# Decay differences computed on VectorE and ScalarE instead of TensorE, in a Mamba-2 and FFN layer

## The chip, the cores and the metric

One Trainium2 chip, one core. The metric is the device time of one execution in microseconds. Each kernel's time is the median of several executions; the profile comes from one further execution.

## The reference: what is computed

The input is x, (2, 512, 512): two sequences of 512 tokens. It is layer-normalized, and the output is x plus a Mamba-2 block plus a small FFN block (a dense projection and a low-rank mix with a clamped ratio of norms). The Mamba-2 block, cut to what matters:

```
proj = xn @ in_proj_w.T                      # gate 8192, conv input 8192 + 2*8*128, dt 128
gate, hBC, dt = split(proj)
hBC = silu(causal_conv4(hBC) + conv_b)       # 4 taps for each channel
hs, B, C = split(hBC)                        # 128 heads of 64; 8 groups of 128 states
dt = softplus(dt + dt_bias);  X = hs * dt;  A_dt = -exp(A_log) * dt
A_cs = cumsum(A_dt) within a chunk of 128 tokens
L[l, s] = exp(A_cs[l] - A_cs[s]) for s <= l  # the decay, per head and chunk
Y_diag = ((C @ B.T) * L) @ X
Y_off  = (C @ states carried from earlier chunks) * exp(A_cs)
y = (Y_diag + Y_off + D * hs) * silu(gate);  group-wise RMS norm;  @ out_proj_w.T
```

All data are fp32. The products of the projections are formed from high and low halves (three matmuls for each product).

## The kernel before

All loops are unrolled, and every engine has its instructions in an order written by hand, tied together by semaphores. There are four stages, each a block of its own.

Stage one: layer norm, the FFN, dt and the cumulative sums of A_dt. The sums, turned so that heads lie on partitions (csT), are cut by VectorE into three bf16 pieces (L416 to L422) and written to DRAM; their exponentials (grow) are written too. Stage two: the 8 groups of B and C: projection, convolution, silu; it ends with the first tile's projections. Stage four: RMS norm and output projection.

Stage three is the largest: 64 tiles of two heads (128 channels). A tile t has two halves b, the two sequences of 512 tokens. With n = t + 1, one turn of the loop works on tile n - 1's scan and on tile n's projections. The orders in one turn are:

- TensorE: fill(n, 0, b) (the projection that gives hs, both halves, into proj_bank); states; segs(n-1, 1); fill(n, 1, b) (the gate's projection, into the same proj_bank); outputs for both halves (L841, L845); turn_hs (L809, transposes); segs(n, 0). Segs (L820) are four bf16 matmuls for each half that form the differences A_cs[l] - A_cs[s] of both heads in PSUM from the three pieces.
- VectorE: skip for two halves (L972, D * hs + y, for tile n-2); scale_hs for two halves (L940, xd = hs * dt, waits for the transposes); mix for b=0 (L949, em * cb); conv for both halves (L535, three instructions each); carry for both halves (L963); mix for b=1.
- ScalarE: split_hi of the next weights (L158); tap_next for two halves (L527, first convolution tap); first_state for two halves (L884); exps(n-1, 1) (L876 absolute value in PSUM, L878 exp into em); silu of hs (L548) and gate (L897); a load of the exp table (L901); exps(n, 0).
- GpSimd: decay for two halves (L1012, xw = xd * to_end, waits for xd); gating for two halves (L1029, tile n-2); scale_c for two halves (L1021, cg); split_lo of the next weights (L162, waits for split_hi); take_tile (L552), a copy of the tile's 8 parameters.
- The DMA queue on SyncE: stores of the gated tile, the segment rows, the growth rows (broadcast to all partitions), the next weight pair.

The tile outputs of half b wait for mix(b), carry(b) and cg(b). The transposes wait for the silu of hs, and so for conv. The next tile's decay matmuls wait until the exponentials have read the shared PSUM banks.

Of the kernel before, what the change touches and what calls it, by code (L numbers as in the profile page):

```python
# [19 lines left out]
F32 = mybir.dt.float32  # L20
F32R = mybir.dt.float32r
BF16 = mybir.dt.bfloat16
# [40 lines left out]
def layer_kernel(nc, x, w_pairs, w_dt, params, dt_bias, a_log, norm_w, w_out,  # L63
                 f_w, f_b, f_a, f_bm, f_p, out):
    pieces_dram = nc.dram_tensor("cs_pieces", [HEADS, 3, T], BF16, kind="Internal").ap()
# [4 lines left out]
    with ExitStack() as top:  # L70
# [15 lines left out]
        ffn_stored, pieces_stored, grow_stored = sem("ffn_stored"), sem("pieces_stored"), sem("grow_stored")  # L86
# [32 lines left out]
        with ExitStack() as front:  # L119
# [10 lines left out]
            par_now = sb("par_now", [P, 2, 2, 8])  # L130
# [3 lines left out]
            seg_s = sb("seg_s", [P, 2, T], BF16)  # L134
            seg_l = sb("seg_l", [P, 2, 2, T], BF16)
            _, pb = alloc(front)
            bank = pb("bank", [P, 8, SEQ])
            proj_bank = bank[:, 0:2]
            consts, bc_par_ready = sem("consts"), sem("bc_par_ready")

            def take(pool, g, k):

                for z in range(2):
                    pool.tensor_copy(par_now[:, k, z], par[:, bass.ds((PAR_B if z else PAR_C) + g, 1)].rearrange("p a w -> p (a w)")).then_inc(bc_par_ready, 1)
# [28 lines left out]
            with ExitStack() as one:  # L173
# [3 lines left out]
                pieces = sb("pieces", [P, 3, T], BF16)  # L177
# [41 lines left out]
                decays, pieces_done, zx_done, grow_done = sem("decays"), sem("pieces_done"), sem("zx_done"), sem("grow_done")  # L219
                grow = sq.rearrange("p c h -> p (c h)")  # L220

# [4 lines left out]
                def _(sp):  # L226
# [17 lines left out]
                    sp.wait_ge(pieces_done, 3)  # L244
                    sp.dma_start(pieces_dram, pieces[:]).then_inc(pieces_stored, 16)
# [5 lines left out]
                def _(pool):  # L251
# [19 lines left out]
                    pool.memset(seg_s[:], 0.0).then_inc(consts, 1)  # L271
                    pool.memset(seg_l[:], 0.0).then_inc(consts, 1)
                    pool.wait_ge(consts, 2)
                    pool.memset(seg_s[0:9], 1.0)
                    pool.memset(seg_l[0:6, :, 1], -1.0)
                    pool.memset(seg_l[0:3, :, 0], -1.0).then_inc(consts, 1)
                    pool.wait_ge(consts, 3)
                    pool.memset(seg_l[0:3, :, 1], 0.0).then_inc(consts, 1)
                    pool.drain().then_inc(consts, 1)
                    pool.wait_ge(ffn_loaded, 96)  # L280
                    take(pool, 0, 0)
                    take(pool, 1, 1)
                    for c in range(TC):
# [1026 lines left out]
```

## Time and profile before

| | |
|---|---|
| median of 3 executions | 1704.06 us (1702.73 to 1704.11) |
| the profiled execution | 1702.81 us |
| its span, first to last instruction | 1701.1 us |
| TensorE busy | 1654.2 us, 97% |
| VectorE busy | 1277.8 us, 75% |
| ScalarE busy | 1026.6 us, 60% |
| GpSimd busy | 843.2 us, 50% |
| mean granted TensorE clock | 0.991 of full speed |

The busy shares are those of the span. Stage three runs from about 209 to 1328 us of the span. In the rows, PE is TensorE, PEld its weight loads, DVE is VectorE, ACT is ScalarE, POOL is GpSimd and SPq the DMA queue of SyncE. Where a row joins several instructions (x6), its duration is that from the first one's start to the last one's end. An instruction's start in the profile can lie ahead of the end of the one before it on the same engine.

### The profile page before, as it was taken

How to read it: one execution, taken by the hardware profiler on the slowest of the kernel's cores; microseconds unless marked ns; L12 is line 12 of the kernel's file. 1: busy time of each engine (PE TensorE's matmuls, PEld its weight loads, DVE VectorE, ACT ScalarE, POOL GpSimd, SP SyncE). 2: the span in 40 equal slices, each digit the busy share in tenths (PEclk: the TensorE clock that was granted, in tenths of full speed). 3: DMA queues.
4: the chain of work that ended last, by engine and by line, in shares of the span. 5: the costliest groups of instructions: out<-in, count | busy, mean ns of one | idle time of the engine just before them, and what ended most of it. 6: DMA issues, size and time to landing. Idle time of an engine off the chain costs nothing. (4 is left out here: it accounts for less than half of the span.)

```text
span 1701.1 us, 28755 instructions
## 1 busy us (share of the span) xinstructions
PE 1654.2 (97%) x10908; PEld 1399.3 (82%) x10908; DVE 1277.8 (75%) x2068; ACT 1026.6 (60%) x1424; POOL 843.2 (50%) x572
## 2 busy tenths in 40 slices
PE   5889999999999999999999999999998899999999
PEld 4678888888888888888888888888887688888887
DVE  5888767676767677676767777676767898888896
ACT  3454467666666767666666767666666454544442
POOL 3612267676767677676767667676766100000000
PEclk9899999999999999999999999999999899999999
DMA  3031133333333323233333323333234643333321
GB/s 133 1 115 41 38 105 121 95 115 102 105 116 101 120 95 120 95 116 105 103 118 102 120 95 116 99 111 110 101 120 149 239 170 129 121 124 147 149 99 50
DMA packets 92280, 187.63 MB, mean 110 GB/s; under 512 B 7280, under 2 KB 43248, under 8 KB 89968
## 3 DMA queue, kind: packets, MB, share of 16 engines
q1 hardware_dynamic: 92144, 185.79, 32.4%
q8 instruction: 88, 1.44, 0.4%
q14 instruction: 48, 0.39, 0.1%
HBM read 146.70 MB, written 39.06 MB: 109 GB/s over the span
## 5 line engine op out<-in xcount | busy, mean ns | idle before, releaser
L58 PE MATMUL bank<-x_hi,w_hi 128*128 128x512 f32 x1152 | 460.4, 400 | 3.0 <-DVE bc L535 1.4
L60 PE MATMUL bank<-x_hi,w_lo 128*128 128x512 f32 x1152 | 451.3, 392 | 0.0
L59 PE MATMUL bank<-x_lo,w_hi 128*128 128x512 f32 x1152 | 450.4, 391 | 0.0
L949 DVE TENSOR_TENSOR em<-em,cb 128x1024 f32<-128x1024 f32 x128 | 232.1, 1814 | 103.6 <-ACT em L878 103.6
L535 DVE SCALAR_TENSOR_TENSOR hs<-bank,par_tile,hs 128x511 f32<-128x511 f32 (+2 forms) x384 | 286.7, 747 | 20.1 <-ACT hs L527 2.4
L1012 POOL TENSOR_TENSOR xw<-xd,to_end 128x384 f32<-128x384 f32 x128 | 104.2, 835 | 348.0 <-DVE xd L940 348.0
L58 PEld LDWEIGHTS bank<-x_hi,w_hi 128*128 128x128 f32 x1152 | 216.7, 188 | 47.7 <-issue 3.5
L60 PEld LDWEIGHTS bank<-x_hi,w_lo 128*128 128x128 f32 x1152 | 216.1, 188 | 46.0
L59 PEld LDWEIGHTS bank<-x_lo,w_hi 128*128 128x128 f32 x1152 | 216.7, 188 | 42.4
L972 DVE SCALAR_TENSOR_TENSOR yg<-hs,par_tile,bank 128x512 f32<-128x512 f32 x128 | 95.7, 747 | 198.3 <-PE bank L845 198.3
L1021 POOL TENSOR_TENSOR cg<-grow,c_ch 128x768 f32<-128x768 f32 x128 | 234.3, 1851 | 0.0
L876 ACT ACTIVATE bank<-bank 128x1024 f32<-128x1024 f32 x128 | 129.1, 1009 | 171.2 <-PE bank L820 171.2
L1029 POOL TENSOR_TENSOR yg<-yg,gate 128x512 f32<-128x512 f32 x128 | 225.1, 1779 | 2.9 <-DVE yg L972 2.9
L162 POOL TENSOR_TENSOR w_lo<-w_raw,w_hi 128x1024 fp32r<-128x1024 f32 x72 | 173.0, 2403 | 85.5 <-ACT w_hi L158 85.5
L841 PE MATMUL bank<-em,xd 128*64 128x128 f32 x2048 | 182.2, 278 | 4.0 <-POOL cg L1021 4.0
L527 ACT ACTIVATE hs<-bank,par_tile 128x512 f32<-128x512 f32 x128 | 99.2, 775 | 115.5 <-PE bank L60 115.5
L845 PE MATMUL bank<-cg,prev 128*64 128x128 f32 x1536 | 150.6, 274 | 0.0
L841 PEld LDWEIGHTS bank<-em,xd 128*64 128x64 f32 x2048 | 123.2, 138 | 26.4 <-issue 26.4
L878 ACT ACTIVATE em<-bank 128x1024 f32<-128x1024 f32 x128 | 131.8, 1029 | 4.1
L1211 DVE TENSOR_REDUCE g_red<-g_sq 128x128 f32<-128x1024 f32 x64 | 126.6, 1978 | 0.0
L1138 ACT ACTIVATE rms<-rms 128x1 f32<-128x1 f32 x64 | 13.0, 204 | 179.8 <-DVE rms L1171 179.8
L963 DVE SCALAR_TENSOR_TENSOR prev<-prev,whole,bank 128x64 f32<-128x64 f32 x512 | 114.8, 277 | 4.5
(170 smaller groups left out, 2950.8 us busy)
## 6 DMA issues: line engine op xcount, KB each, us to landing
grow<-cs_grow SPq DMA_DIRECT2D x128, 384.0 KB, 4.0
w_raw<-w_pairs SPq DMA_DIRECT2D x72, 512.0 KB, 4.3
gated<-yg SPq DMA_DIRECT2D x128, 256.0 KB, 2.0
g_raw<-gated SPq DMA_DIRECT2D x15, 2048.0 KB, 8.2
cb<-w_out SPq DMA_DIRECT2D x16, 1024.0 KB, 7.2
xt<-x SPq DMA_DIRECT2D x4, 512.0 KB, 5.3
x_plus_ffn<-cb SPq DMA_DIRECT2D x8, 256.0 KB, 2.1
acc<-x_plus_ffn SPq DMA_DIRECT2D x1, 2048.0 KB, 10.7
```

The lines of the kernel that those rows point to most:

```text
L58: pe.matmul(out, a_hi, b_hi, start=first, stop=False)
L59: pe.matmul(out, a_hi, b_lo, start=False, stop=False)
L60: return pe.matmul(out, a_lo, b_hi, start=False, stop=last)
L162: pool.tensor_tensor(w_lo[:, slot], w_raw[:], w_hi[:, slot].bitcast(F32), ALU.subtract).then_inc(ring["lo"], 1)
L535: dve.scalar_tensor_tensor(dst[:, back:], bank[:, 0:SEQ - back], now[:, TAPS - 1 - back:TAPS - back], dst[:, back:], ALU.mult, ALU.add).th ...
L841: last = pe.matmul(y_bank[b][bass.ts(h, HD), c], xd[:, b, c, bass.ts(h, HD)], em[:, b, h, c], start=True, stop=c == 0)
L845: last = pe.matmul(y_bank[b][bass.ts(h, HD), c], prev[:, b, c - 1, bass.ts(h, HD)], cg[:, b, h, c - 1], start=False, stop=True)
L876: act.activation(seg_bank[:], seg_bank[:], ACT.Abs).then_inc(s["abs_done"], 1)
L878: act.activation(em[:, b].rearrange("p h c l -> p c h l"), seg_bank[:], ACT.Exp, scale=-1.0).then_inc(s["exp_done"], 1)
L949: dve.tensor_tensor(em[:, b].rearrange("p h c l -> p h (c l)"), em[:, b].rearrange("p h c l -> p h (c l)"), cb[:, b, q:q + 1].rearrange("p ...
L1021: pool.tensor_tensor(cg[:, b].rearrange("p h c l -> p h (c l)"), grow[:, b], c_ch[:, t % G, b:b + 1].rearrange("p b c l -> p b (c l)").to_ ...
L1029: pool.tensor_tensor(yg[:, b], yg[:, b], gate[:, t % 2, b], ALU.mult).then_inc(s["gated"], 1)
```

## The change

The decay matmuls go. Instead, the cumulative sums are written to DRAM in fp32 with one row for each head (cs_dram), and kept token-wise in SBUF (cs_tok, filled once by eight TensorE transposes and a ScalarE copy in stage one). In stage three each tile loads the rows of its two heads, broadcast to all partitions (rows, 512 KB for each half). For half 0, VectorE forms min(row - own, 0) with one tensor_scalar for each chunk and head, eight of 128x128. For half 1, ScalarE forms Relu(own - row) with eight activations. The exponential then runs in place in em.

The order on VectorE becomes: skip, skip, scale_hs, scale_hs, drop, conv(n, 0), mix(n-1, 0), carry, carry, mix(n-1, 1), conv(n, 1). On ScalarE: drop, tap(n, 0), exps for both halves, tap(n, 1), first_state for both, split_hi, silu of hs 0, gates, silu of hs 1, exp table. On the DMA queue the next tile's rows come first in a turn, half 1 and then half 0, each waiting for that half's drops.

The hs and gate projections have their own PSUM banks (hs_bank, gate_bank) in place of the shared proj_bank, and both gate projections of the first tile move to stage two. The parameters are read in place (par[:, t]) and no longer copied by GpSimd.

```diff
-                proj_bank = bank[:, 0:2]
+            hs_bank, gate_bank = bank[:, 0:2], bank[:, 2:4]
...
 stage one, VectorE
-                    dve.tensor_copy(pieces[:, 0], csT).then_inc(pieces_done, 1)
-                    dve.wait_ge(pieces_done, 1)
-                    rest = mag.rearrange("p c h -> p (c h)")
-                    link(dve.tensor_tensor(rest, csT, pieces[:, 0], ALU.subtract))
-                    dve.tensor_copy(pieces[:, 1], rest).then_inc(pieces_done, 1)
-                    dve.wait_ge(pieces_done, 2)
-                    dve.tensor_tensor(pieces[:, 2], rest, pieces[:, 1], ALU.subtract).then_inc(pieces_done, 1)
+                    dve.tensor_copy(cs_rows, csT).then_inc(cs_kept, 1)
...
 stage one, TensorE, between the projections
+                        if f == 2:
+                            pe.wait_ge(cs_kept, 1)
+                            pe.wait_ge(m_done, TC)
+                            for c in range(TC):
+                                last = pe.transpose(bank[:, 6 + c // NC, bass.ts(c % NC, HEADS)], cs_rows[:, bass.ts(c, CH)], ident[:])
+                            last.then_inc(cs_turned, 1)
...
 stage three, DMA queue
+                    def cs_for(t, b):
+                        if t:
+                            sp.wait_ge(s[DROPS[b]], 2 * NC * t)
+                        two_heads = cs_dram[2 * t:2 * t + 2, bass.ts(b, SEQ)]
+                        sp.dma_start(rows[:, b], two_heads.partition_broadcast(P)).then_inc(rows_loaded[b], 16)
...
                     for n in range(1, TILES + 2):
+                        if n < TILES:
+                            for b in reversed(range(BATCH)):
+                                cs_for(n, b)
...
-                        if 2 <= n + 1 < TILES:
-                            after(sp, "seg_full", (n - 1) * 2 + 1)
-                            segments(sp, n + 1, (n + 1) % 2)
...
 stage three, TensorE
+                            after(pe, "taps", u - 2)
+                            project(pe, hs_bank[:, b], t % 2, z, b).then_inc(s["filled"], 1)
+                        else:
                             after(pe, "gate_ready", u - 2)
-                        else:
-                            after(pe, "taps", u)
-                        project(pe, proj_bank[:, b], t % 2, z, b).then_inc(s["filled"] if z == 0 else gate_filled, 1)
+                            project(pe, gate_bank[:, b], t % 2, z, b).then_inc(gate_filled, 1)
...
-                        segs(n - 1, 1)
...
-                            segs(n, 0)
...
 stage three, ScalarE
+                    def drop(t):
+                        u = t * 2 + 1
+                        act.wait_ge(rows_loaded[1], (t + 1) * 16)
+                        after(act, "y_full", u - 2)
+                        for c, h in per_chunk_head(1):
+                            act.activation(em[:, 1, h, c], rows[:, 1, h, bass.ts(c, CH)], ACT.Relu, scale=-1.0,
+                                           bias=cs_at(t, 1, c, h)).then_inc(s["drops1"], 1)
...
                     def exps(t, b):
-                        after(act, "seg_full", u)
-                        after(act, "y_full", u - 2)
-                        act.activation(seg_bank[:], seg_bank[:], ACT.Abs).then_inc(s["abs_done"], 1)
-                        after(act, "abs_done", u)
-                        act.activation(em[:, b].rearrange("p h c l -> p c h l"), seg_bank[:], ACT.Exp, scale=-1.0).then_inc(s["exp_done"], 1)
+                        act.wait_ge(s[DROPS[b]], 2 * NC * (t + 1))
+                        act.activation(em[:, b], em[:, b], ACT.Exp, scale=(1.0, -1.0)[b]).then_inc(s["exp_done"], 1)
...
 stage three, VectorE
+                    def drop(t):
+                        u = t * 2
+                        dve.wait_ge(rows_loaded[0], (t + 1) * 16)
+                        after(dve, "y_full", u - 2)
+                        for c, h in per_chunk_head(0):
+                            dve.tensor_scalar(em[:, 0, h, c], rows[:, 0, h, bass.ts(c, CH)], cs_at(t, 0, c, h), 0.0,
+                                              ALU.subtract, ALU.min).then_inc(s["drops0"], 1)
...
                         for b in range(BATCH):
                             scale_hs(n - 1, b)
+                        drop(n - 1)
+                        if n < TILES:
+                            conv(dve, n, n, 0)
                         mix(n - 1, 0)
-                        if n < TILES:
-                            for b in range(BATCH):
-                                conv(dve, n, n, b)
                         for b in range(BATCH):
                             carry(n - 1, b)
                         mix(n - 1, 1)
+                        if n < TILES:
+                            conv(dve, n, n, 1)
...
 stage three, GpSimd
                             split_lo(pool, n + 1 + G, (n + 1) % 2)
-                            take_tile(pool, n + 1, n + 1)
```

## Rows read from the trace of the kernel before

**Rows 1.** Busy time of the engines in one tile, clock, DMA share, GB/s

```profile
core 0: us, PE busy (x) PEld busy (x) DVE busy (x) ACT busy (x) POOL busy (x), PEclk, DMA share, GB/s
614.54:631.97 17.43, 17.43 (x136) 14.92 (x133) 12.34 (x21) 11.92 (x16) 12.17 (x8) 1.00 0.31 108
```

**Rows 2.** Timeline of TensorE: start, duration (us), instruction; around the decay matmuls

```profile
604.03 0.60 PE L820 MATMUL bank<-seg_l,seg_s 128*128 128x256 bf16 x4
604.38 0.48 PE L58 MATMUL bank<-x_hi,w_hi 128*128 128x512 f32 x1
...
614.54 0.48 PE L58 MATMUL bank<-x_hi,w_hi 128*128 128x512 f32 x1
...
631.97 0.48 PE L58 MATMUL bank<-x_hi,w_hi 128*128 128x512 f32 x1
```

**Rows 3.** Timeline of VectorE in the same tile

```profile
614.64 0.68 DVE L940 TENSOR_TENSOR xd<-bank,dt 128x512 f32<-128x512 f32 x1
616.92 1.83 DVE L949 TENSOR_TENSOR em<-em,cb 128x1024 f32<-128x1024 f32 x1 [1.61 <-ACT em L878]
618.68 4.77 DVE L535 SCALAR_TENSOR_TENSOR hs<-bank,par_tile,hs 128x511 f32<-128x511 f32 x6
623.37 1.86 DVE L963 SCALAR_TENSOR_TENSOR prev<-prev,whole,bank 128x64 f32<-128x64 f32 x8
...
630.80 0.75 DVE L972 SCALAR_TENSOR_TENSOR yg<-hs,par_tile,bank 128x512 f32<-128x512 f32 x1 [0.78 <-PE bank L845]
```

**Rows 4.** Timeline of GpSimd in the same tile

```profile
614.80 0.83 POOL L1012 TENSOR_TENSOR xw<-xd,to_end 128x384 f32<-128x384 f32 x1 [5.22 <-DVE xd L940]
...
616.38 1.29 POOL L1029 TENSOR_TENSOR yg<-yg,gate 128x512 f32<-128x512 f32 x1
617.63 2.28 POOL L1029 TENSOR_TENSOR yg<-yg,gate 128x512 f32<-128x512 f32 x1
619.87 3.62 POOL L1021 TENSOR_TENSOR cg<-grow,c_ch 128x768 f32<-128x768 f32 x2
623.45 2.39 POOL L162 TENSOR_TENSOR w_lo<-w_raw,w_hi 128x1024 fp32r<-128x1024 f32 x1
```

**Rows 5.** Stage one, timelines of VectorE and GpSimd; durations by line (min/median/max, ns)

```profile
18.60 4.94 DVE L374 TENSOR_SCALAR xn<-xt,mv,ln 128x512 f32<-128x512 f32 x1
23.46 1.48 DVE L374 TENSOR_SCALAR xn<-xt,mv,ln 128x512 f32<-128x512 f32 x1
...
59.15 0.68 DVE L402 TENSOR_SCALAR xn<-xn 128x1024 f32<-128x1024 f32 x1
...
18.70 4.57 POOL L267 TENSOR_TENSOR fw_lo<-fw,fw_hi 128x2048 fp32r<-128x2048 f32 x1 [5.54 <-ACT fw_hi L305]
23.22 1.44 POOL L267 TENSOR_TENSOR fa_lo<-fa,fa_hi 128x512 fp32r<-128x512 f32 x1
...
L374 DVE TENSOR_SCALAR xn<-xt,mv,ln x8: 534/544/4944, 9.7 to 25.3; 128x512 f32<-128x512 f32 x8
...
L949 DVE TENSOR_TENSOR em<-em,cb x128: 1219/1830/2279, 215.9 to 1317.5; 128x1024 f32<-128x1024 f32 x128
```

**Rows 6.** Groups by line, ScalarE: busy us, mean ns, then idle before

```profile
L878 ACT ACTIVATE em<-bank 128x1024 f32<-128x1024 f32 x128 | 131.8, 1029 | 4.1
L527 ACT ACTIVATE hs<-bank,par_tile 128x512 f32<-128x512 f32 x128 | 99.2, 775 | 115.5 <-PE bank L60 115.5
L901 ACT ACT_TABLE_LOAD x64 | 82.1, 1283 | 1.2
L158 ACT ACTIVATE w_hi<-w_raw 128x1024 fp32r<-128x1024 f32 x72 | 75.9, 1054 | 1.6 <-DMA w_raw<-w_pairs 1.6
L884 ACT ACTIVATE prev<-bank 128x128 f32<-128x128 f32 x128 | 35.0, 273 | 25.0 <-PE bank L829 25.0
```

**Rows 7.** Timeline of TensorE after two gaps, in stages one and two

```profile
51.21 0.80 PE L58 MATMUL bank<-fw_hi,x_hi 128*128 128x512 f32 x1 [2.62 <-DVE cb L384]
...
103.41 0.47 PE L58 MATMUL bank<-x_hi,w_hi 128*128 128x512 f32 x1 [1.35 <-DVE bc L535]
```

**Rows 8.** DMA issues: KB each, median us from issue to landing

```profile
grow<-cs_grow SPq DMA_DIRECT2D x128, 384.0 KB, 4.0
```

More of the change, by code:

```diff
@@ L64, in layer_kernel @@
                  f_w, f_b, f_a, f_bm, f_p, out):
[L65 removed]
+    cs_dram = nc.dram_tensor("cs_rows", [HEADS, T], F32, kind="Internal").ap()
     grow_dram = nc.dram_tensor("cs_grow", [HEADS, T], F32, kind="Internal").ap()
@@ L133, in layer_kernel @@
             dtr = sb("dtr", [P, TC, HEADS])
-            seg_s = sb("seg_s", [P, 2, T], BF16)
-            seg_l = sb("seg_l", [P, 2, 2, T], BF16)
+            cs_tok = sb("cs_tok", [P, TC, HEADS])
             _, pb = alloc(front)
             bank = pb("bank", [P, 8, SEQ])
-            proj_bank = bank[:, 0:2]
[L139 to L144, printed above, removed]
+            par_bc = lambda z, g: par[:, (PAR_B if z else PAR_C) + g]
+            par_of = lambda t: par[:, t]
             filled2 = sem("filled2")
@@ L749, in layer_kernel, with per_chunk_head, cs_at @@
                 by_head = lambda a: a.rearrange("p c (h d) -> p c h d", d=HD)
+                DROPS = ("drops0", "drops1")
+                def per_chunk_head(b):
+                    return [(c, h) for c in range(NC) for h in range(2)]
+                def cs_at(t, b, c, h):
+                    return cs_tok[:, NC * b + c, 2 * t + h:2 * t + h + 1]
                 bb = ExitStack()
@@ L769, in _ @@
                     for b in range(BATCH):
+                        cs_for(0, b)
+                    for b in range(BATCH):
                         growth(0, b)
@@ L810, in turn_hs @@
                         last.then_inc(s["hs_turned"], 1)
-                    def segs(t, b):
-                        u = t * 2 + b
-                        q = t % 2
-                        if b == 0:
-                            pe.wait_ge(seg_loaded[q], (t // 2 + 1) * 32)
-                        after(pe, "exp_done", u - 1)
-                        for c in range(NC):
-                            last = pe.matmul(seg_bank[:, c], seg_s[:, q, bass.ts(NC * b + c, CH)],
-                                             seg_l[:, q, :, bass.ts(NC * b + c, CH)], start=True, stop=True)
-                        last.then_inc(s["seg_full"], 1)
                     def states(t, b):
@@ L993, in _ @@
                             scale_hs(n - 1, b)
+                        drop(n - 1)
+                        if n < TILES:
+                            conv(dve, n, n, 0)
                         mix(n - 1, 0)
-                        if n < TILES:
-                            for b in range(BATCH):
-                                conv(dve, n, n, b)
                         for b in range(BATCH):
```

124 lines of the change are left out of this document (44 added, 80 removed).

## The prediction

> **What bounds the kernel now.** I began with the engines' busy time over one tile of the third stage, then read TensorE's own order of work, then the other three engines over the same tile. The reader is to see in the first view that TensorE is busy for all of the 17.43 us of a tile, at its full clock (1.00, the 2.4 GHz level), while VectorE has 12.34, ScalarE 11.92 and GpSimd 12.17 us of work [rows 1]. The same piece of work comes again 17.43 us later on TensorE and nothing there waits [rows 2]. 63 such steps are some 1098 of the 1701.1 us, and only there does the change put repeated work. So a tile costs what TensorE has to do, as long as every other engine's chain fits into that time. The question of the change is whether VectorE's chain still does.
>
> **What is removed from TensorE.** The four decay matmuls start at 604.03 and the next projection at 604.38 [rows 2]: 0.35 us, twice a tile, 0.70 in all. With nothing else in the way a tile would take 16.73 us.
>
> **What ScalarE gets.** It loses two passes of absolute value and gets eight Relu passes of 128x128; the nearest row, a 128x128 copy, is 0.27 us, so 2.2 us, about what goes. They sit at the head of its list, ahead of the first convolution tap, which waits for a projection. They write another half of em than VectorE does, and I see nothing behind them that is late. The two exponentials stay at 1.03 us [rows 6], but the first now waits for VectorE's eight drops, and behind it in ScalarE's queue stand the second exponential, the tap of the other half (0.78), two state copies (0.27 each) and the split of the next weights (1.05) [rows 6]. No row shows a Relu between an Exp and an Identity. If it needed table loads, each would be at the 1.28 us that the existing loads take [rows 6]; one would end on the path before the carry, about 1 us a tile. I take none and keep 1 us for the range. The Trainium skill, "ScalarE: Activation LUTs", section "Table sets: the hidden batching unit", says that relu is in every table set; by it the price is nothing, and no run so far shows it.
>
> **What VectorE gets: eight drops.** These are eight tensor_scalar instructions of 128x128 fp32, SBUF to SBUF, for half b=0. The trace has two of this kind. One of 128x1024 took 0.68 us where 1024 elements at the rate of the other passes take 1.2, and one of 128x512 took 0.534 at best [rows 5]. So the kind runs at about 0.52 ns an element and 0.15 to 0.27 us fixed; a drop alone is some 0.22 to 0.33 us. Alone, eight would cost about 2.2 us (0.26 from one to the next): VectorE would have 14.6 of 16.73 us.
>
> But they are not alone. At 18.60 such an instruction started just before a GpSimd tensor_tensor of 4.57 us, and took 4.94 instead of 0.53: it ended 0.27 us after GpSimd's ended, which is its own data time [rows 5]. The next one, starting at 23.46, met GpSimd's next instruction (23.22, 1.44 us, to 24.66) and ended at 24.94, again 0.28 after it. So two in a row each waited for a whole GpSimd instruction, and did not slip in together. The same turn-taking stands in every tile of the third stage: the mix needs 1.22 us alone [rows 5] but takes 1.83, from 616.92, because GpSimd's gating runs to 617.67; GpSimd's second gating then starts at 617.63 and takes 2.28 instead of 1.29, to 619.91, since the mix holds it off until 618.75 [rows 3, 4]. The convolution instructions read one operand from PSUM and show no such wait: six of them take 4.77 us, 0.8 each, beside a busy GpSimd [rows 3].
>
> The Trainium skill has this as a rule: "SBUF — State Buffer", section "Who interferes with whom", says that the engines share a pair of ports as an exclusive lock, and that tensor_scalar in its two-port mode is among those that take it. By that rule the drops block and are blocked, and the sum is the one I go by; without it the sum is that of the second rival below. The traced waits of 4.94 and 1.48 us agree.
>
> **Where the drops now fall.** VectorE's order is skip, skip, xd, xd, eight drops, convolution b=0, mix, carry, mix, convolution b=1. GpSimd starts its first decay at 614.80, some 0.1 us after the first xd ended (the second xd starts at 614.64) [rows 3, 4], and then has six instructions without a pause: decay 0.83 twice, gating 1.27 twice (1.29 the undisturbed row), cg 1.81 twice, 7.8 us in all [rows 4]. Count from the end of the first xd. The first drop waits for the first decay, GpSimd's second decay waits for that drop, and so on: one drop behind each of six instructions. A held-off instruction gets back some 0.1 of its fixed part (gating ended 1.16 after the mix), and a drop adds 0.07 to 0.1 of data time. So drop 6 ends at about 0.1 + 7.8 + 0.1 = 8.0, and two more, alone, make 8.4. Bounds: 7.9 if the handing over costs nothing; 10.6 if each of the eight shows its full 0.33 on top of 7.8 + 0.1. I take 8.4, because the handing over in [rows 4, 5] showed the fixed parts hidden each time.
>
> The rest of the chain, in us after the first xd ended: drops 8.4; convolution b=0 2.35 (half of 4.77 [rows 3]), to 10.75; mix 1.22, to 11.9; carry 1.86, to 13.7. ScalarE meanwhile: 8.4 + 2 x 1.03 + 0.78 + 2 x 0.27 + 1.05 is 12.9, and only then can GpSimd split the low halves (2.39 [rows 4]), to 15.3. Before, this split ran earlier because the high split led ScalarE's tile. The second mix meets it, waits from 13.7 to 15.3, ends at 16.35. Convolution b=1 2.35, to 18.7; two skips 1.42, xd 0.6: 20.7. Seams overlap by a few hundredths each; I take **20.6 us a tile, against 17.43**. TensorE, with 16.73 us of work, then idles about 4 us a tile in three gaps: before the first outputs about 1.5 (projections end at 11.5, the carry of b=0 at 12.9), before the second nearly 2, and about 0.8 before the last transposes, which wait for convolution b=1 and its silu. The drop's place is what costs: convolution b=0 used to run where the drops now wait.
>
> **What is moved at no cost.** The broadcast rows are two transfers of 512 KB a tile. 384 KB land in 4.0 us [rows 8], so 512 in about 5.3. SP issues the one for b=0 only after drop 8, ahead of the stores, the growth rows and the weights, with 12 us before its next use; the stores' next reader is the skip at 18.7, the growth rows are wanted some 4 us into the next tile, the weights 13. If that cover went, a late row transfer would add its own delay in full. With 1 MB more the DMA share goes from 0.31 towards a half. The own banks take away TensorE's wait for the taps; it waited nowhere for them, so nothing. The parameter copies were the last of GpSimd's work in a tile; their end is worth nothing. In the first stage four pieces passes become one copy, worth 2 us, and eight transposes on TensorE cost under 1.
>
> **Sum.** 63 steps x (20.6 - 17.43) = +200; the first has no gating, -2.4; the last tile's outputs come about 3 later, as the drops now stand ahead of its mixes; first stage -1. Together +199 on the profiled 1702.8 us (span 1701.1, 1.7 around it; the median is 1704.06, 1.3 above): **1902 us**.
>
> **The rivals.**
> First: as above, but TensorE's new gaps lower its clock. After a gap of 2.62 us in the first stage the first matmul took 0.80 us, where the same one at 2.4 GHz takes 0.48 [rows 2]; after one of 1.35 us it took 0.47 [rows 7]. My largest gap, about 2, lies between, and three come in a tile. If only the outputs and transposes ran slow, some 2 us more a tile: 63 x 2 on top, about 2030; a whole slow tile would be far more. Chance 0.07.
> Second, and on the other side: the 128x128 drops don't take turns with GpSimd, because a drop is too short or its form runs at the single rate. Then they end at 0.6 + 2.1 = 2.7, the chain is 2.7 + 12.2 = 14.9, TensorE sets the tile at 16.73: -0.7 x 63 - 1 = **1658**. For it: nothing in the trace is as short as a drop. Against it: both long tensor_scalars waited, in full. It decides from drops ending before 17.43 - 12.2 = 5.2. Chance 0.10.
> Third: they take turns, but two drops pass per turn. The last ends after the second gating, at 4.9; a tile is about 17.1, hence 1683. Against it: of two in a row at 23.46 only one passed. Chance 0.05.
> Fourth: the row transfers come late and set the tile. Against it: 12 us of cover for 5. Any time from 1700; chance 0.02.
>
> **How the numbers follow.** The forecast has 0.76. Its own range comes from drops ending at 7.9 to 10.6 (a tile of 20.1 to 22.8: 1870 to 2040), with 30 us below it for seams that overlap more and the low split coming sooner. So 1830 to 2040; with the half of the first rival that it takes in it holds nearly 8 in 10, and the fast rivals at 1658 to 1683 stay outside it. A measurement can tell 0.2% (3.4 us) from no change. Slower: 0.76 + 0.07 and most of the fourth, 0.85; faster: 0.10 and most of the third, 0.13; same 0.02.
>
> **What would show it.** In the profile after: the drops' mean near 1 us rather than 0.3, one ending just behind each of GpSimd's six instructions; TensorE's busy share about 85% with gaps ahead of the outputs, put down to the mix; no decay matmuls; a tile of 20.6; the second mix behind the low split. I am wrong if the drops' mean is near 0.3 us, or if the tile is at 16.7 with TensorE never idle.

## The result and the profile after

The kernel after takes 1855.37 us (median of 4 executions, 1853.82 to 1856.04) against 1703.39 us before (1702.33 to 1704.11) on the same chip: a ratio of 1.0891, with a 95% interval of 1.0873 to 1.0910. It is slower, as forecast, and inside the range, but 47 us below the predicted 1902. The profiled execution has a span of 1852.1 us and a mean granted clock of 0.993.

The first view is from the page of after: busy time and share by engine, the group of the drops with their mean, and the DMA issues of the new rows and of the growth rows, which answer to [rows 8].

```profile
PE 1625.6 (88%) x10404; PEld 1347.1 (73%) x10404; DVE 1732.9 (94%) x2577; ACT 1029.9 (56%) x1809; POOL 694.4 (37%) x486
...
L960 DVE TENSOR_SCALAR em<-rows,cs_tok 128x128 f32<-128x128 f32 x512 | 489.4, 1024 | 1.5 <-DMA rows<-cs_rows 1.5
...
rows<-cs_rows SPq DMA_DIRECT2D x128, 512.0 KB, 4.2
grow<-cs_grow SPq DMA_DIRECT2D x128, 384.0 KB, 5.8
```

VectorE is now nearly always busy. A drop takes 1024 ns in the mean. VectorE waited for the new row transfers once, for 1.5 us, and ScalarE once, for 4.3 us, both in the first tile; so they cost nothing later, though they are large.

The next view answers to [rows 1]: the same columns, over one tile of after.

```profile
622.10:642.00 19.90, 17.02 (x127) 14.13 (x125) 19.69 (x29) 11.97 (x22) 10.07 (x7) 1.00 0.45 146
```

Before, TensorE worked through all 17.43 us. Now it works 17.02 of 19.90 and VectorE 19.69: the bound has changed places. The clock stays at 1.00, the 2.4 GHz level.

**Where the 151 us are.** The first xd of stage three starts at 207.3 us and the second xd of the last tile at 1458.7 in after; in before these are 212.2 and 1311.7. Less the 0.6 us from the first xd of a tile to its second, and divided by 63, that is 19.85 us a tile against 17.44. So 63 x 2.41 = +151.9 us come from the steady tiles, -4.9 from ahead of them, +4.0 from behind them (394.0 against 390.0 left to the end of the span). The sum, +151.0, is the difference of the spans, 1852.1 - 1701.1. The same measure is used for every kernel below.

**The chain of one tile.** These rows answer to [rows 3]: VectorE's timeline of one tile of after.

```profile
643.32 1.28 DVE L906 TENSOR_TENSOR xd<-bank,dt 128x512 f32<-128x512 f32 x2
644.51 7.74 DVE L960 TENSOR_SCALAR em<-rows,cs_tok 128x128 f32<-128x128 f32 x8
652.18 2.30 DVE L509 SCALAR_TENSOR_TENSOR hs<-bank,par,hs 128x511 f32<-128x511 f32 x3
654.40 1.22 DVE L915 TENSOR_TENSOR em<-em,cb 128x1024 f32<-128x1024 f32 x1
655.53 1.86 DVE L929 SCALAR_TENSOR_TENSOR prev<-prev,whole,bank 128x64 f32<-128x64 f32 x8
657.31 2.46 DVE L915 TENSOR_TENSOR em<-em,cb 128x1024 f32<-128x1024 f32 x1
659.69 2.30 DVE L509 SCALAR_TENSOR_TENSOR hs<-bank,par,hs 128x511 f32<-128x511 f32 x3
661.91 1.39 DVE L938 SCALAR_TENSOR_TENSOR yg<-hs,par,bank 128x512 f32<-128x512 f32 x2
663.23 1.28 DVE L906 TENSOR_TENSOR xd<-bank,dt 128x512 f32<-128x512 f32 x2
```

There is no hole in it. From one xd to the next are 19.91 us, of which the eight drops hold 7.74. The first xd ends at 644.00, so the drops end 8.25 us behind it. The second mix takes twice what the first does.

GpSimd's timeline beside it answers to [rows 4]:

```profile
644.08 1.63 POOL L989 TENSOR_TENSOR xw<-xd,to_end 128x384 f32<-128x384 f32 x2 [5.30 <-DVE xd L906]
645.66 2.54 POOL L1006 TENSOR_TENSOR yg<-yg,gate 128x512 f32<-128x512 f32 x2
648.17 3.61 POOL L998 TENSOR_TENSOR cg<-grow,c_ch 128x768 f32<-128x768 f32 x2
656.33 2.36 POOL L155 TENSOR_TENSOR w_lo<-w_raw,w_hi 128x1024 fp32r<-128x1024 f32 x1 [4.54 <-ACT w_hi L151]
```

Its six instructions run without a pause from 644.08 to 651.78, and the drops end 0.47 us behind the last. The low split begins at 656.33, and the second mix, which starts at 657.31, ends 1.08 us behind it (659.77 against 658.69).

The turn-taking itself stands in single rows, one tile earlier. First VectorE's drops one by one; ahead of them stand the eight drops of the first tile, during which GpSimd is idle (its decays end at 209.73 and its growth products start at 212.84):

```profile
210.09 1.66 DVE L960 TENSOR_SCALAR em<-rows,cs_tok 128x128 f32<-128x128 f32 x8 [1.48 <-DMA rows<-cs_rows]
...
624.61 0.48 DVE L960 TENSOR_SCALAR em<-rows,cs_tok 128x128 f32<-128x128 f32 x1
625.01 0.87 DVE L960 TENSOR_SCALAR em<-rows,cs_tok 128x128 f32<-128x128 f32 x1
625.80 1.33 DVE L960 TENSOR_SCALAR em<-rows,cs_tok 128x128 f32<-128x128 f32 x1
627.06 1.33 DVE L960 TENSOR_SCALAR em<-rows,cs_tok 128x128 f32<-128x128 f32 x1
...
631.89 0.47 DVE L960 TENSOR_SCALAR em<-rows,cs_tok 128x128 f32<-128x128 f32 x2
```

Then GpSimd's instructions one by one:

```profile
624.17 0.83 POOL L989 TENSOR_TENSOR xw<-xd,to_end 128x384 f32<-128x384 f32 x1 [5.30 <-DVE xd L906]
624.96 0.83 POOL L989 TENSOR_TENSOR xw<-xd,to_end 128x384 f32<-128x384 f32 x1
625.76 1.30 POOL L1006 TENSOR_TENSOR yg<-yg,gate 128x512 f32<-128x512 f32 x1
```

Each drop ends some 0.1 us behind one GpSimd instruction (625.09 and 625.00, 625.88 and 625.79, 627.13 and 627.06) and takes that instruction's time, not its own. The next two, left out here, take 1.86 and 1.87 beside the growth products (1.83 each). The last two, with GpSimd silent, take 0.47 together. Eight drops cost 1.66 us in the first tile and 7.75 in this one. The Trainium skill, "SBUF — State Buffer", section "Who interferes with whom", states an exclusive lock on the shared ports for as long as an instruction runs; these rows agree, with 7.75 us against 1.66.

TensorE's timeline answers to [rows 2]: where it resumes after each gap of one tile, with the idle time before it in brackets.

```profile
642.80 0.66 PE L787 MATMUL bank<-ident,hs 128*128 128x128 f32 x4 [0.56 <-ACT hs L522]
...
656.61 0.66 PE L807 MATMUL bank<-em,xd 128*64 128x128 f32 x8 [0.88 <-issue]
...
659.82 0.66 PE L807 MATMUL bank<-em,xd 128*64 128x128 f32 x8 [1.47 <-DVE em L915]
```

The three gaps are 2.9 us together. They are where the prediction put them, and smaller than it had them. The profile names no releaser for the first of them ("issue"). The projections ahead of it end at about 655.7 and the carry of half 0 at about 656.5, so that carry is the likely one.

### The profile page after: what moved, and what is told of

It reads as the page before. It is cut to its first block and busy times, and to the rows that moved or that the text cites. A ratio compares the mean times of both kernels' runs of the same rounds, so it can differ in the third digit from the quotient of the medians.

```text
span 1852.1 us, 28479 instructions
## 1 busy us (share of the span) xinstructions
PE 1625.6 (88%) x10404; PEld 1347.1 (73%) x10404; DVE 1732.9 (94%) x2577; ACT 1029.9 (56%) x1809; POOL 694.4 (37%) x486
## 5 line engine op out<-in xcount | busy, mean ns | idle before, releaser
L960 DVE TENSOR_SCALAR em<-rows,cs_tok 128x128 f32<-128x128 f32 x512 | 489.4, 1024 | 1.5 <-DMA rows<-cs_rows 1.5
L807 PE MATMUL bank<-em,xd 128*64 128x128 f32 x2048 | 188.3, 279 | 152.2 <-DVE em L915 90.3
L846 ACT ACTIVATE em<-em 128x1024 f32<-128x1024 f32 x128 | 128.6, 1053 | 316.5 <-DVE em L960 316.5
L509 DVE SCALAR_TENSOR_TENSOR hs<-bank,par,hs 128x511 f32<-128x511 f32 (+2 forms) x384 | 286.0, 745 | 13.1 <-ACT hs L501 4.0
L522 ACT ACTIVATE hs<-hs 128x512 f32<-128x512 f32 x128 | 80.7, 630 | 182.6 <-DVE hs L509 181.9
L1006 POOL TENSOR_TENSOR yg<-yg,gate 128x512 f32<-128x512 f32 x128 | 163.4, 1297 | 8.1 <-DVE yg L938 8.1
L840 ACT ACTIVATE em<-rows,cs_tok 128x128 f32<-128x128 f32 x512 | 156.0, 387 | 4.3 <-DMA rows<-cs_rows 4.3
L811 PE MATMUL bank<-cg,prev 128*64 128x128 f32 x1536 | 155.5, 274 | 0.0
L787 PE MATMUL bank<-ident,hs 128*128 128x128 f32 x512 | 83.7, 286 | 35.7 <-ACT hs L522 34.8
```

What stands on the lines that cost most here:

```text
L509: dve.scalar_tensor_tensor(dst[:, back:], bank[:, 0:SEQ - back], now[:, TAPS - 1 - back:TAPS - back], dst[:, back:], ALU.mult, ALU.add).th ...
L807: last = pe.matmul(y_bank[b][bass.ts(h, HD), c], xd[:, b, c, bass.ts(h, HD)], em[:, b, h, c], start=True, stop=c == 0)
L811: last = pe.matmul(y_bank[b][bass.ts(h, HD), c], prev[:, b, c - 1, bass.ts(h, HD)], cg[:, b, h, c - 1], start=False, stop=True)
L840: act.activation(em[:, 1, h, c], rows[:, 1, h, bass.ts(c, CH)], ACT.Relu, scale=-1.0, bias=cs_at(t, 1, c, h)).then_inc(s["drops1"], 1)
L960: dve.tensor_scalar(em[:, 0, h, c], rows[:, 0, h, bass.ts(c, CH)], cs_at(t, 0, c, h), 0.0, ALU.subtract, ALU.min).then_inc(s["drops0"], 1)
L1006: pool.tensor_tensor(yg[:, b], yg[:, b], gate[:, t % 2, b], ALU.mult).then_inc(s["gated"], 1)
```

## The experiments

Ten kernels, each the kernel after with an edit (there is no number 8). All but kernel 9 were timed in 3 rounds beside the kernel before (7 executions each time, medians 1703.01 to 1703.64). Tile is the steady tile, measured as above.

| kernel | edit | median us | ratio to before, 95% | tile us |
|---|---|---|---|---|
| after | none | 1855.37 | 1.0891 (1.0873 to 1.0910) | 19.85 |
| 1 | two wide instructions for the drops | 1642.49 | 0.9642 (0.9628 to 0.9657) | 16.52 |
| 2 | all drops on ScalarE | 1638.24 | 0.9621 (0.9607 to 0.9636) | 16.50 |
| 3 | six drops on VectorE | 1838.19 | 1.0791 (1.0773 to 1.0809) | 19.57 |
| 4 | first mix no longer ahead of the low split | 1881.24 | 1.1045 (1.1028 to 1.1061) | 20.23 |
| 5 | four drops on VectorE | 1643.83 | 0.9655 (0.9641 to 0.9669) | 16.54 |
| 6 | gating of one column | 1724.12 | 1.0125 (1.0110 to 1.0140) | 17.81 |
| 7 | drops with an operand in PSUM | 1642.31 | 0.9648 (0.9632 to 0.9665) | 16.52 |
| 9 | fills of GpSimd in stage one | 1857.58 (one execution) | | 19.87 |
| 10 | high and low split late | 1779.85 | 1.0447 (1.0430 to 1.0464) | 18.65 |
| 11 | as 4, and the low split waits for the first mix | 1817.81 | 1.0671 (1.0655 to 1.0687) | 19.26 |

**Kernel 7: the same eight drops, with an operand in PSUM.** The theory is that an instruction takes turns with GpSimd when all its operands lie in SBUF. This edit keeps eight instructions of the same size in the same place, but lets one operand come from PSUM, as the convolution has it. In tiles 1 to 63 the minimum is then taken with numbers of y and not with zero. Values above the diagonal are masked afterwards; one on or below it would be altered where y is smaller, so the kernel is there for its time alone. The first tile keeps the old form, which the lines below leave out.

```diff
-                            dve.tensor_scalar(em[:, 0, h, c], rows[:, 0, h, bass.ts(c, CH)], cs_at(t, 0, c, h), 0.0,
-                                              ALU.subtract, ALU.min).then_inc(s["drops0"], 1)
+                            dve.scalar_tensor_tensor(em[:, 0, h, c], rows[:, 0, h, bass.ts(c, CH)], cs_at(t, 0, c, h),
+                                                     y_bank[0][:, NC - 1], ALU.subtract, ALU.min).then_inc(s["drops0"], 1)
```

> The same eight drops at the same place on VectorE, 128x128 with the same pointer operand and semaphores, but as scalar_tensor_tensor whose second tensor lies in PSUM (the last chunk of y's bank) in place of the constant 0, from the second tile on; the decay values above the diagonal are then clamped by other numbers. The convolutions have this form (one operand in PSUM) and never wait for GpSimd. Theory (only the drops' form, SBUF to SBUF with one source, makes them take turns): about 0.3 us each, drops end at about 3 after the first xd, TensorE sets the tile at 16.5, 1640 us. Rival (small size, pointer operand, semaphores or the place are what costs): the tile stays at 19.85, 1855 us.

The first row is VectorE's, the second one tile's busy times in the columns of [rows 1].

```profile
639.98 2.15 DVE L964 SCALAR_TENSOR_TENSOR em<-rows,cs_tok,bank 128x128 f32<-128x128 f32 x8
...
622.50:639.02 16.52, 16.52 (x126) 14.16 (x126) 15.71 (x29) 12.25 (x23) 11.09 (x7) 1.00 0.49 176
```

Eight drops take 2.15 us instead of 7.74, though each alone is slower (337 to 347 ns) than an undisturbed tensor_scalar drop. TensorE is the bound again and the whole kernel is 213 us faster than after. Nothing of the order, the transfers or the instruction count was changed. So the loss is the waiting of the drops for GpSimd, and not that VectorE has eight more instructions. The edit changes two things together, the operand and the instruction's form. That the operand decides is borne out by two other rows of after with one form, tensor_tensor: xd, which reads PSUM, takes 677 to 687 ns in all 128 cases, though the second of each pair runs beside a decay of GpSimd; the mix, all in SBUF, takes 1.22 us alone and 2.46 beside the low split.

The waits for the low split did not go away: the second mix takes 3.44 us in kernel 7 (2.90 in kernel 1), but VectorE now has time for it.

**Kernel 1: same traffic, two instructions.** If each drop waits for one GpSimd instruction, then fewer and wider instructions wait less often.

```diff
-                        for c, h in per_chunk_head(0):
-                            dve.tensor_scalar(em[:, 0, h, c], ...
+                        own = cs_tok[:, 0:NC, 2 * t:2 * t + 2].rearrange("p c (h o) -> p h c o", o=1)
+                        dve.tensor_tensor(em[:, 0], rows[:, 0].rearrange("p h (c l) -> p h c l", l=CH),
+                                          own.to_broadcast([P, 2, NC, CH]), ALU.subtract).then_inc(s["drops0"], NC)
+                        dve.wait_ge(s["drops0"], 2 * NC * t + NC)
+                        dve.tensor_scalar(em[:, 0], em[:, 0], 0.0, None, ALU.min).then_inc(s["drops0"], NC)
```

> Half 0's eight drops become two instructions over 1024 elements: a tensor_tensor subtract (rows minus the own sums broadcast) and a tensor_scalar min with 0, in place. Everything else as in the changed kernel. Theory (a VectorE drop waits for one whole GpSimd instruction, so what counts is the number of instructions): the subtract follows the first decay and ends 2.0 us after the first xd, the min follows the second decay and ends at about 3.3, against 8.2 now; the chain is 3.3 + 11.7 = 15.0, less than TensorE's 16.7, so a tile of 16.7 and about 1656 us. Rival (the cost is that the drops stand ahead of the convolution at all, or their traffic): VectorE still does its drops there, with more element time; the tile stays above 18 us, over 1735 us.

VectorE's two instructions of a tile:

```profile
623.67 1.48 DVE L960 TENSOR_TENSOR em<-rows,cs_tok 128x1024 f32<-128x1024 f32 x1
625.25 1.14 DVE L963 TENSOR_SCALAR em<-em 128x1024 f32<-128x1024 f32 x1
```

The two instructions move more data than the eight did and take 2.7 us with their waits. The tile is 16.52, so the eight were dear by their number. Part of the waiting goes over to GpSimd, whose two decays take 2.61 us here instead of 1.63; TensorE's work covers that too. Kernels 1 and 2 were forecast at 1656 and at 1656 to 1690 and are faster than that, mainly for the reason that the next rows show.

A tile that TensorE bounds also shows what the decay matmuls were worth. TensorE's timeline, this kernel's, from the transposes and from the state matmuls to the projection behind each:

```profile
621.69 1.09 PE L787 MATMUL bank<-ident,hs 128*128 128x128 f32 x8
622.54 0.47 PE L58 MATMUL bank<-x_hi,w_hi 128*128 128x512 f32 x1
...
628.09 1.50 PE L795 MATMUL bank<-xw,b_tok 128*128 128x128 f32 x12
629.35 0.48 PE L58 MATMUL bank<-x_hi,w_hi 128*128 128x512 f32 x1
```

The same places in before, which end at the projections of 614.54 and 604.38 in [rows 2]:

```profile
602.69 1.50 PE L829 MATMUL bank<-xw,b_tok 128*128 128x128 f32 x12
...
613.25 1.09 PE L809 MATMUL bank<-ident,hs 128*128 128x128 f32 x8
614.18 0.60 PE L820 MATMUL bank<-seg_l,seg_s 128*128 128x256 bf16 x4
```

The transposes to the projection took 1.29 us and take 0.85, the states 1.69 and take 1.26: 0.87 us a tile, where I had 0.70. The four decay matmuls also start later behind the fp32 ones (0.93 after the transposes) than the projection does (0.85).

**Kernels 2, 5 and 3: the dose.** Drops go over to ScalarE, where they are Relu(own - row) as for half 1: all eight, four, or two of them. Kernel 2 gives ScalarE the order drops 0, tap 0, exponential 0, drops 1, states, exponential 1, tap 1. In 3 and 5 the exponential of half 0 is done in two instructions, as its two parts have opposite signs. The edit of 5:

```diff
 ScalarE, after its own drops
+                        for c, h in per_chunk_head(0)[4:]:
+                            act.activation(em[:, 0, h, c], rows[:, 0, h, bass.ts(c, CH)], ACT.Relu, scale=-1.0,
+                                           bias=cs_at(t, 0, c, h)).then_inc(s["drops0"], 1)
 VectorE
-                        for c, h in per_chunk_head(0):
+                        for c, h in per_chunk_head(0)[:4]:
```

> All sixteen drops of a tile on ScalarE (Relu), none on VectorE; ScalarE's order is drops 0, tap 0, exp 0, drops 1, state copies, exp 1, tap 1. Theory: VectorE's chain loses 8.2 us, ScalarE has some 15 of 16.7 us, TensorE sets the tile at 16.7 to 17.2: 1656 to 1690 us. Rival (ScalarE's sixteen small instructions of 0.3 us become the chain): a tile of 18 or more, over 1735 us. Rival (the broadcast row transfers or the DMA load hold the tile): no change from 1855.

> As the six-drop kernel, but with four drops on VectorE and four of half 0 on ScalarE. Theory: four drops wait for the two decays and the two gatings and end at 4.3, below the 5.2 from which TensorE sets the tile; 16.5 us a tile, 1640 to 1655 us. Six drops gave 19.57, so a straight line through eight and six would give about 19.3 and 1820 us.

> Six of half 0's eight drops stay on VectorE, the last two (chunk 3) go to ScalarE behind its own eight; half 0's exponential is two instructions. Theory: GpSimd has six instructions in this stretch and the drops wait one for each, so the sixth ends when the eighth nearly did: drops end at 7.8 instead of 8.2, a tile of 19.6 to 19.9, 1835 to 1855 us. Rival (each drop costs its mean, 0.96 us, by itself: the pointer operand, the small size or the semaphore): two fewer are worth 1.9 us a tile, 1735 us.

VectorE's drops in kernel 5, in kernel 3, and one whole tile of kernel 2 in the columns of [rows 1]:

```profile
642.50 3.78 DVE L968 TENSOR_SCALAR em<-rows,cs_tok 128x128 f32<-128x128 f32 x4
```

```profile
641.28 7.35 DVE L968 TENSOR_SCALAR em<-rows,cs_tok 128x128 f32<-128x128 f32 x6
```

```profile
620.00:636.50 16.50, 16.50 (x127) 14.15 (x126) 11.49 (x22) 14.30 (x31) 11.55 (x7) 1.00 0.52 180
```

With 8, 6, 4 and no drops on VectorE the tile is 19.85, 19.57, 16.54 and 16.50 us. This is no straight line, and it is what one drop behind each GpSimd instruction gives. Six drops meet all six instructions, the two long growth products among them (1.83 each), and save only the undisturbed last two (7.35 instead of 7.74). Four drops meet only the short ones, end after 3.78 us, and TensorE's work covers the rest. The second rival's point of decision, drops that end before 5.2 us, lies between the two. Kernel 2 is the fastest of all: ScalarE has 14.30 us of work in 16.50, and its eight additional activations take 2.4.

**Kernel 6: a shorter partner.** The gating of GpSimd works on one column of 512 here, so most of the gating is left out of the result; its two instructions stay.

```diff
-                        pool.tensor_tensor(yg[:, b], yg[:, b], gate[:, t % 2, b], ALU.mult).then_inc(s["gated"], 1)
+                        pool.tensor_tensor(yg[:, b, 0:1], yg[:, b, 0:1], gate[:, t % 2, b, 0:1], ALU.mult).then_inc(s["gated"], 1)
```

> The changed kernel, only GpSimd's gating multiplies 1 column in place of 512 (the gate is left out of the rest). VectorE's work is untouched. Theory (a drop lasts as long as the GpSimd instruction it meets): the third and fourth drop wait 0.2 us each in place of 1.3, the drops end at 6.1 in place of 8.2, the tile is 17.8 and the time 1726 us. Rival (GpSimd was never what the drops waited for): no change from 1855.

VectorE's drops, and GpSimd's two gatings:

```profile
639.13 5.63 DVE L960 TENSOR_SCALAR em<-rows,cs_tok 128x128 f32<-128x128 f32 x8
```

```profile
640.28 0.37 POOL L1006 TENSOR_TENSOR yg<-yg,gate 128x1 f32<-128x1 f32 x2
```

GpSimd's gatings lose 2.17 us and VectorE's drops 2.11, with no drop altered. The tile falls by 2.04. VectorE's drops last what GpSimd's work lasts.

**Kernel 10: the second mix without the low split.** ScalarE's high split goes behind the silu of hs 0 and the gates, so that the low split comes when the mixes are done.

```diff
 ScalarE
-                        if n + 1 < TILES:
-                            act.wait_ge(gate_filled, n * 2)
-                            split_hi(act, n + 1 + G, (n + 1) % 2)
...
+                        if n + 1 < TILES:
+                            act.wait_ge(gate_filled, n * 2)
+                            split_hi(act, n + 1 + G, (n + 1) % 2)
```

> The changed kernel, with one edit on ScalarE: the split of the next weights' high halves comes after the silu of half 0 and the gates in place of ahead of them, so that GpSimd's low split starts some 3 us later and after the second mix has started. Theory (the second mix of the changed kernel waits 1.2 us for the low split): the mix takes 1.22, the low split waits for it or follows it, and the tile is 18.6 to 18.9, 1775 to 1790 us. If the low split then comes too late for the next projection, TensorE waits for it and the gain is smaller. Rival (the mix's wait is slack): 1855.

The second mix, and the low split that used to be ahead of it:

```profile
651.63 1.22 DVE L916 TENSOR_TENSOR em<-em,cb 128x1024 f32<-128x1024 f32 x1
```

```profile
653.54 2.36 POOL L155 TENSOR_TENSOR w_lo<-w_raw,w_hi 128x1024 fp32r<-128x1024 f32 x1 [7.45 <-ACT w_hi L151]
```

The mix takes 1.22 instead of 2.46, 1.24 us less, and the tile falls by 1.20. This is the prediction's second wait by itself. The 16.5 us of a tile that TensorE bounds are not reached, because the drops still take their turns.

**Kernels 4 and 11: another order of the exponentials.** Kernel 4 gives each half's exponential its own semaphore and has ScalarE do half 1 first, then the tap, the states, and half 0 last.

```diff
-                        for b in range(BATCH):
-                            exps(n - 1, b)
+                        exps(n - 1, 1)
...
+                        exps(n - 1, 0)
```

> Only ScalarE's order in a tile changes: exp of half 1, tap 1 and the state copies run before it waits for VectorE's drops; then exp of half 0 and the split of the high halves. Theory (the second mix waits for GpSimd's low split, which waits for ScalarE's queue behind the drops): the high split starts some 1.7 us earlier, the low split ends before the second mix asks, and the mix takes 1.22 instead of 2.44: a tile of 18.6 to 18.8, 1775 to 1785 us. Rival (that wait is slack that comes back elsewhere): same as the changed kernel, 1855.

This missed by some 100 us, and on the other side. First the mixes of two tiles in VectorE's timeline, then the low splits beside them in GpSimd's:

```profile
640.21 1.22 DVE L915 TENSOR_TENSOR em<-em,cb 128x1024 f32<-128x1024 f32 x1
...
659.26 3.43 DVE L915 TENSOR_TENSOR em<-em,cb 128x1024 f32<-128x1024 f32 x1
```

```profile
640.19 3.46 POOL L155 TENSOR_TENSOR w_lo<-w_raw,w_hi 128x1024 fp32r<-128x1024 f32 x1 [2.60 <-ACT w_hi L151]
...
659.23 2.38 POOL L155 TENSOR_TENSOR w_lo<-w_raw,w_hi 128x1024 fp32r<-128x1024 f32 x1 [2.59 <-ACT w_hi L151]
```

The mix and the low split ask within a tenth of a microsecond of each other. In the one tile the mix goes first and the split takes 3.46; in the other the split goes first and the first mix takes 3.43. Over the 63 steps from tile to tile the first mix takes 3.43 us in 36, which last 21.15 us in the mean, and 1.22 in 27, nearly all of 19.06 us. The wait that I had thought removed had only moved to the first mix. TensorE's rows after that mix show something more; the idle time is in brackets, and the last row is of four matmuls that take 0.39 to 0.42 at 2.4 GHz:

```profile
663.68 1.12 PE L807 MATMUL bank<-em,xd 128*64 128x128 f32 x8 [3.10 <-DVE em L915]
664.56 0.67 PE L811 MATMUL bank<-cg,prev 128*64 128x128 f32 x4
```

After the gap of 3.10 us the matmuls ran at the lower level (1.2 GHz) until about 666.3, and the execution's mean clock is 0.967. This is the mechanism of the first rival, in another kernel. It didn't follow every such gap: after one of 3.12 us in another tile the groups of four took 0.42 at once. Of the 36 tiles with a gap of 2.9 to 3.1 us, 24 have groups of four that take over 0.6 us. They last 21.28 us in the mean, and the other 12 last 20.90. By that difference the lower clock cost 24 x 0.38, some 9 of the kernel's 1881 us.

Kernel 11 keeps this order and makes the low split wait until the mix of half 0 is done:

```diff
+                            pool.wait_ge(s["m_ready"], 2 * n - 1)
```

> The kernel in which ScalarE runs exp 1, tap 1 and the copies first (1881 us), with one edit: GpSimd's low split waits until the first mix has ended. In that kernel the low split and the first mix ask within 0.1 us of each other (659.23 and 659.26; 640.19 and 640.21): where the low split is first, the mix takes 3.43 in place of 1.22 and TensorE idles 3.1 us. Theory (that near tie is what made it slow): the first mix always takes 1.22, the low split runs from 11.85 to 14.25 after the first xd, the second mix ends at 15.3 in place of 15.8, the tile is 19.4, 1826 us. Rival (something else in ScalarE's order costs): it stays near 1881.

It takes 1817.81, and its tile 19.26. The first mix is 1.22 again, the second 1.83. That is near its own forecast of 19.4. Ordering the two takes back 0.97 us of kernel 4's 20.23, so it was the collision, with the lower clock behind it, and not the order of the exponentials, that made kernel 4 slower than after. The other half microsecond, down to the 18.6 to 18.8 forecast for kernel 4, is still a wait of a mix for the low split: the split starts when the first mix ends, and the second takes 1.83 instead of 1.22.

**Kernel 9: what the head gained.** With the decay matmuls their constants went too, and so six fills of GpSimd in stage one (1.79 to 3.51 us each), beside which a tensor_scalar of VectorE at 44.9 took 2304 ns in before; without them it took 695 in after, at 43.6. This kernel puts six fills of these lengths back, into buffers that are not yet in use, to see whether the head's 4.9 us come from that.

```diff
 stage one, GpSimd, behind the low splits
+                    one, two = as16(hs), as16(gate)
+                    pool.memset(two[:, 0:2048], 0.0).then_inc(again, 1)
...
```

> The changed kernel with the six memsets of the old segment tiles put back on GpSimd in the first stage (into tiles that are not in use yet). Theory: the 1024-element tensor_scalar of the first stage waits for a memset again, 2.3 us in place of 0.69, and the first xd starts 1.5 to 4 us later than in the changed kernel (207.3); the tile stays at 19.85. Rival: the head start of 4.9 us came from the pieces and barriers alone, and the first xd stays within 0.5 us.

It is inconclusive. The head is 208.9 us, but kernels with the stage one of after have between 207.3 and 209.9. And in this run the pass of VectorE went first, and the fill that started behind it at 44.88 waited. VectorE's row:

```profile
44.80 0.69 DVE L388 TENSOR_SCALAR xn<-xn 128x1024 f32<-128x1024 f32 x1 [2.35 <-ACT xn L314]
```

So the head's gain is 2.3 to 4.9 us, and which of the removed work it belongs to stays open.

## Why the prediction held, and where it missed

**The bound before, and that VectorE takes it over.** Shown. TensorE has gaps and VectorE 19.69 of 19.90 us; kernels 1, 2, 5 and 7, in which the drops end early, all have tiles of 16.50 to 16.54 with TensorE as the bound.

**Decay matmuls at 0.70 us a tile.** Too small. The tile without them is 16.50 to 16.54, not 16.73: 0.90 to 0.94 us, of which kernel 1's timeline finds 0.87 at the two places. The step counted from the first decay matmul's start and left out that it starts late. In after it doesn't matter, as TensorE is not the bound there; the second rival's 1658 would have been some 1644, and kernel 7 takes 1642.

**Eight drops that take turns, ending 8.4 us behind the first xd.** Right in kind and nearly in size: 8.25. The lower bound of 7.9 and the six instructions of GpSimd (7.70 measured, 7.8 predicted) hold. Kernels 7, 1, 5, 3 and 6 each change what this step needs (the kind of operand, the number of instructions, the length of the partner) and each time the tile follows.

**The step that failed in size: the tile of 20.6 us.** It measures 19.85; 63 x 0.75 is 47 us. (The measured mean takes in the first interval, 18.0 us long, for which the prediction had a term of its own, -2.4, where 1.9 is measured; the head gave 3.9 more than forecast, the tail took 1.0 more.) The drops' own bounds led to no less than 1870, and 1855 lies below that. It is inside the stated range only by the 30 us that were added for seams that overlap more and a low split that comes sooner, and these two are what happened. Step by step in the shown tile, in us from the end of the first xd:

| end of | predicted | measured |
|---|---|---|
| drops | 8.4 | 8.25 |
| convolution b=0 | 10.75 | 10.48 |
| first mix | 11.9 | 11.62 |
| carry | 13.7 | 13.39 |
| ScalarE's high split | 12.9 | 12.25 |
| low split | 15.3 | 14.69 |
| second mix | 16.35 | 15.77 |
| convolution b=1 | 18.7 | 17.99 |
| skips and the next xd | 20.7, taken as 20.6 | 19.91 |

The path runs from the drops through ScalarE to the low split and the second mix. Of the 0.79 us, 0.15 are the drops, 0.42 ScalarE's queue up to the low split's start (12.33), 0.13 the convolution, 0.08 the skips and xd. For ScalarE I added up durations of single rows (2 x 1.03, 0.78, 2 x 0.27, 1.05), which is 4.43 us; 8.4 + 4.43 is 12.83, and the 12.9 of the prediction is 0.07 too much by itself. Its rows in the same tile:

```profile
652.29 2.01 ACT L846 ACTIVATE em<-em 128x1024 f32<-128x1024 f32 x2 [5.02 <-DVE em L960]
654.21 0.76 ACT L501 ACTIVATE hs<-bank,par 128x512 f32<-128x512 f32 x1
654.87 0.43 ACT L852 ACTIVATE prev<-bank 128x128 f32<-128x128 f32 x2
655.18 1.07 ACT L151 ACTIVATE w_hi<-w_raw 128x1024 fp32r<-128x1024 f32 x1
```

From 652.29 to 656.25 are 3.96 us, though no single duration is far from its row of before: each instruction starts about 0.1 us ahead of the end of the one before it. "Seams overlap by a few hundredths each" was the sentence that failed: it is about a tenth for each of five on ScalarE and for most on VectorE. That could be read in [rows 3], where the convolution (618.68) starts 0.07 ahead of the end of the mix (618.75), and the carry (623.37) 0.08 ahead of the convolution's (623.45).

**The second mix behind the low split.** Right: 2.46 instead of 1.22, and kernel 10 gives the 1.24 back.

**TensorE's gaps 1.5, near 2, 0.8.** Measured 0.88, 1.47, 0.56, at the three places named. Their sizes are those of a chain 0.8 us too long and a second mix 0.6 too late. TensorE is busy for 88% where about 85% were forecast. That these gaps would be put down to the mix holds for the second alone; the first has no releaser in the profile.

**No table load for Relu.** Right. Stage three has 127 loads in both kernels, two a tile, and eight Relus take 2.44 us for the 2.2 predicted; nothing waits for them. By the rule that the prediction named, of the Trainium skill, "ScalarE: Activation LUTs", section "Table sets: the hidden batching unit", that relu is in every table set, no load was to come; the trace agrees, with these 127.

**Row transfers.** Estimated 5.3 us, measured 4.2, hidden. The neighbours got slower (gated stores 4.8, from 2.0; growth rows 5.8, from 4.0 [rows 8]), also hidden.

**Head and tail.** Predicted -1 and +3, measured -4.9 and +4.0; up to 2.6 of the head is scatter between kernels that share it.

**The rivals.** Turn-taking absent, or two drops to a turn: excluded by the single rows and by kernel 7. A lowered clock: not in after (0.993), whose largest gap in the shown tile is 1.47; kernel 4 shows that gaps of 2.9 to 3.1 us, twice that, can do it. Late rows: excluded, as the two engines waited 5.8 us for them in all, in the first tile.

## What to carry to other kernels

Count instructions, not elements, when VectorE works on fp32 from SBUF to SBUF beside a busy GpSimd: in these kernels each ended behind one whole instruction of GpSimd, so eight that take 0.2 us each alone cost what six others last. Make them few and wide, give them an operand in PSUM, or put them on ScalarE; here each of these turned a loss of 9% into a gain of nearly 4%. A wait that TensorE's work covers costs nothing, and there are still some in the fastest kernels. And add up a long chain from start to start in a timeline, not from durations.

## What the hardware showed beyond the forecast

GpSimd lost nothing to the drops: its six instructions took 7.70 us beside them, where before, beside one wide mix, one gating took 2.28 instead of 1.29 [rows 4]. A 128x128 drop fits into the handing over; a mix of 1.22 us doesn't. Which of a mix and a low split goes first when both ask within 0.1 us differs from tile to tile, and it decides on which engine the wait lies (3.43 or 3.46 us in kernel 4, the split first in 36 tiles). Gaps of 2.9 to 3.1 us on TensorE were followed by the lower clock in 24 of kernel 4's tiles and not in 12, and the gaps of 1.45 and 1.47 in after's tiles were not. And removing four bf16 matmuls of 128x256 between fp32 ones was worth 0.43 to 0.44 us, not the 0.35 from their start to the next.
